# Second product of a feed-forward quarter issued in four pieces between the sections of the block products

## What was changed

On TensorE the four slot tiles of the second product of quarter u-1 are issued one behind each section of quarter u's block products (P1 and P5; P2 and P6; P7 and P3; P4). Number and shape of all matmuls stay. The first quarter step and the last second product of all stay in one piece. VectorE and ScalarE issue the splits in another order: those of quarter u's W2 at the start of its step where they stood at its end, W1's third group behind the second relu where it stood behind the fourth, and two of the four x groups likewise in the quarter before a new expert. `finish` is cut into four single tiles put between the other work of that step, and the count that frees y_ps is kept by tile.

```diff
-            def first_product(i, u):
-                new = u == QN
...
+            def first_and_fifth(i, u):
                 pe.wait_ge(s_w1lo, steps(i, u, len(GROUPS)) + 1)
...
-            def second_product(i, q):
-                pe.wait_ge(s_w2lo, steps(i, q + 1, 2))
-                if q == 0:
-                    pe.wait_ge(s_y, steps(i, 0, 1) + 1)
-                pe.wait_ge(s_accf, steps(i, q + 1, QF) + NT)
-                for s in range(SB):
-                    for jj in range(QF):
-                        for a, w in PARTS:
...
+            def second_product(i, q, s):
+
+                first, last_q = q % QN == 0, q % QN == QN - 1
+                if first:
+                    pe.wait_ge(s_y, steps(i, q, 1) + s + 1)
+                if s == 0:
+                    pe.wait_ge(s_w2lo, steps(i, q + 1, 2))
+                    pe.wait_ge(s_accf, steps(i, q + 1, QF) + NT)
+                for jj in range(QF):
+                    for a, w in PARTS:
...
+            def step(i, u):
+                first_and_fifth(i, u)
+                second_product(i, u - 1, 0)
+                second_and_sixth(i, u)
+                second_product(i, u - 1, 1)
+                seventh_and_third(i, u)
+                second_product(i, u - 1, 2)
+                fourth(i, u)
+                second_product(i, u - 1, 3)
...
             with pe.Fori(0, E - 1) as i:
-                for u in range(1, QN + 1):
-                    first_product(i, u)
-                    second_product(i, u - 1)
...
+                for u in range(2, QN + 2):
+                    step(i, u)
...
 # ScalarE
             def step(i, u, last=False):
                 copies(i, u)
-                relus_and_w1(i, u, not last)
-                if u == QN - 1 and not last:
-                    for grp in range(len(GROUPS)):
-                        split_x(i, grp)
                 for half in range(2):
                     split_w2(i, u, half)
+                relus_and_w1(i, u, not last)
...
 # VectorE
+            def step(i, u, last=False):
+                new, done = u == QN - 1 and not last, u == QN
+                for half in range(2):
+                    split_w2(i, u, half)
+                add_fifths(i, u)
+                if done:
+                    take_scale(i)
+                    finish(i, 0)
+                if not last:
+                    split_w1(i, u, 0)
+                    split_w1(i, u, 1)
                 dve.wait_ge(s_prod, event(i, u, P7A))
                 end_fourth(u, 0)
+                hidden_lo(i, u, 0)
                 dve.wait_ge(s_prod, event(i, u, P7B))
                 end_fourth(u, 1)
+                if done:
+                    finish(i, 1)
+                hidden_lo(i, u, 1)
+                if new:
+                    split_x(i, 0)
+                    split_x(i, 1)
+                elif not last:
+                    split_w1(i, u, 2)
+                if done:
+                    finish(i, 2)
+                hidden_lo(i, u, 2)
+                hidden_lo(i, u, 3)
+                if new:
+                    split_w1(i, u, 2)
                 if not last:
+                    split_w1(i, u, 3)
+                if new:
+                    split_x(i, 2)
+                    split_x(i, 3)
+                if done:
+                    finish(i, 3)
```

More of the change, by code:

```diff
@@ L548, in put_rows @@
             def put_rows(e, s):
-                pool.wait_ge(s_y, SB * e + s + 2)
+                pool.wait_ge(s_y, SB * (e + 1) + s + 1)
                 pool.indirect_dma_start(
@@ L730, in relus_and_w1 @@
             def relus_and_w1(i, u, more):
+                new = more and u == QN - 1
                 if more:
@@ L739, in relus_and_w1 @@
                 relu(i, u, 1)
+                if new:
+                    split_x(i, 0)
+                    split_x(i, 1)
+                elif more and u > 1:
+                    split_w1(i, u, 2)
                 act.wait_ge(s_prod, event(i, u, P4A))
@@ L743, in relus_and_w1 @@
                 relu(i, u, 3)
+                if new or u == 1:
+                    split_w1(i, u, 2)
                 if more:
-                    split_w1(i, u, 2)
                     split_w1(i, u, 3)
+                if new:
+                    split_x(i, 2)
+                    split_x(i, 3)
             act.wait_ge(s_tp, 2)
@@ L1066, in split_x, with take_scale @@
                                         ALU.subtract).then_inc(s_xelo, 1)
-            def finish(i):
-                dve.wait_ge(s_y, steps(i, 0, 1) + 1)
+            def take_scale(i):
+                dve.wait_ge(s_y, steps(i, 0, 1) + SB)
                 nc.vector.tensor_copy(p_cur[:, :], p_all[:, bass.ds(i, 1), :].rearrange("p o s -> p (o s)")
@@ L1073, in finish, with add_fifths @@
                 dve.wait_ge(s_xg, i * 64 + 64)
-                for s in range(SB):
[L1075 to L1079, removed]
+            def finish(i, s):
+                dve.wait_ge(s_f2, steps(i, 0, 1) + s + 1)
+                nc.vector.scalar_tensor_tensor(rows[:, 1, s, :], y_ps[:, s, :], p_cur[:, s:s + 1],
+                                               rows[:, 1, s, :], ALU.mult, ALU.add).then_inc(s_y, 1)
+            def add_fifths(i, u):
                 dve.wait_ge(s_copied, steps(i, u, 4) + 2)
@@ L1085, in adds, with second_step @@
                 add_fifth(u, 1)
+            def second_step():
+                add_fifths(0, 1)
+                dve.wait_ge(s_prod, event(0, 1, P7A))
+                end_fourth(1, 0)
+                split_w2(0, 0, 0)
+                dve.wait_ge(s_prod, event(0, 1, P7B))
+                end_fourth(1, 1)
+                split_w2(0, 0, 1)
+                split_w1(0, 1, 0)
+                for tile in range(QF):
+                    hidden_lo(0, 1, tile)
+                for grp in range(1, len(GROUPS)):
+                    split_w1(0, 1, grp)
+                for half in range(2):
+                    split_w2(0, 1, half)
@@ L1092, in adds @@
                 dve.wait_ge(s_prod, event(i, u, P7B))
                 end_fourth(u, 1)
[L1094 to L1100, removed]
-                if not last:
[L1102 to L1108, removed]
+                if done:
+                    finish(i, 1)
@@ L1143, in _ @@
             dve.wait_ge(s_x0t, 4)
-            dve.sem_inc(s_y, 1)
+            dve.sem_inc(s_y, SB)
             dve.sem_inc(s_xelo, 1)
-            adds(0, 1)
-            rest_of_step(0, 1)
+            second_step()
             make_tables()
@@ L1155, in _ @@
                             transpose_chunk(k)
-                    adds(i, u)
-                    rest_of_step(i, u)
+                    step(i, u)
                     if u == QN - 2:
@@ L1162, in _ @@
                             transpose_chunk(k)
-                    if u == QN:
-                        finish(i)
             for u in range(2, QN):
-                adds(E - 1, u, last=(u == QN - 1))
-                rest_of_step(E - 1, u, u == QN - 1)
-            finish(E - 1)
+                step(E - 1, u, u == QN - 1)
+            take_scale(E - 1)
+            for s in range(SB):
+                finish(E - 1, s)
         @block.tensor
@@ L1426, in first_quarter, with wait_x @@
                 multiply(P4, lower(0)[1][:, LEFT], 1).then_inc(s_prod, 1)
-            def first_product(i, u):
-                new = u == QN
-                def x_split(grp):
-                    if new:
-                        pe.wait_ge(s_xelo, steps(i, 0, 1) + grp + 2)
+            def wait_x(i, u, grp):
+                if u == QN:
+                    pe.wait_ge(s_xelo, steps(i, 0, 1) + grp + 2)
+            def first_and_fifth(i, u):
                 pe.wait_ge(s_w1lo, steps(i, u, len(GROUPS)) + 1)
-                x_split(0)
+                wait_x(i, u, 0)
                 pe.wait_ge(s_accf, steps(i, u, QF) + NT - 3)
@@ L1439, in first_product @@
                 pe.wait_ge(s_w1lo, steps(i, u, len(GROUPS)) + 2)
-                x_split(1)
+                wait_x(i, u, 1)
                 multiply(P5, lower(u)[0][:, RIGHT], 0).then_inc(s_prod, 1)
@@ L1444, in first_product, with second_and_sixth @@
                 multiply(P5, lower(u)[1][:, RIGHT], 1).then_inc(s_prod, 1)
+            def second_and_sixth(i, u):
                 pe.wait_ge(s_copied, steps(i, u, 4) + 2)
@@ L1450, in first_product, with seventh_and_third @@
                 multiply(P2, upper(u)[1][:, LEFT], 1).then_inc(s_prod, 1)
+            def seventh_and_third(i, u):
                 pe.wait_ge(s_w1lo, steps(i, u, len(GROUPS)) + 3)
-                x_split(2)
+                wait_x(i, u, 2)
                 pe.wait_ge(s_add, steps(i, u, 4) + 1)
                 multiply(P7, lower(u)[0][:, LEFT], 0).then_inc(s_prod, 1)
-                x_split(3)
+                wait_x(i, u, 3)
                 multiply(P3, upper(u)[0][:, RIGHT], 0).then_inc(s_prod, 1)
@@ L1459, in first_product, with fourth @@
```

(30 more changed lines are left out.)

## The program it belongs to

```python
h = jnp.einsum('bsd,bdh->bsh', x, W[cat_ids]) + b[cat_ids][:, None, :]
probs = softmax(h.reshape(t, d) @ Wr)                  # 4096 tokens, 8 experts
eidx = argmax(probs); p_tok = probs[eidx]              # rank in expert < 512 is kept
xe = h[dispatch]                                       # 8 x 512 x 512
hid = jnp.maximum(jnp.einsum('ecd,edf->ecf', xe, W1), 0.0)   # F = 2048
ye = jnp.einsum('ecf,efd->ecd', hid, W2) * p_tok
return x + scatter(ye)
```

## Where the time went without the edit

| | value |
|---|---|
| median of three runs | 806.08 us |
| profiled execution | 806.61 us, its span 804.8 us |
| PE busy | 790.8 us, 98% of the span, 5255 matmuls |
| DVE busy | 567.0 us, 70% |
| ACT busy | 350.7 us, 44% |
| POOL busy | 501.5 us, 62% |
| granted TensorE clock | 0.999 |
| chain that ended last | PE 82%: y_ps L1474 43%, acc_ps L1378 20%, tp_ps L1378 19% |

### Its profile

How to read it: one execution, slowest core, us unless ns; L and a number is a source line. 1 busy time by engine, 2 the same in 40 slices (tenths; PEclk the granted TensorE clock), 3 DMA queues, 4 the chain that set the end, 5 groups by cost and what they waited for, 6 DMA issues and landing times.

```text
span 804.8 us, 14176 instructions
## 1 busy us (share of the span) xinstructions
PE 790.8 (98%) x5255; PEld 702.8 (87%) x5255; DVE 567.0 (70%) x764; ACT 350.7 (44%) x541; POOL 501.5 (62%) x396
## 2 busy tenths in 40 slices
PE   8999988999999999999999999999999999999997
PEld 5778877899999999999999999999999999999996
DVE  5677898777855796479647964796588757786531
ACT  4322336446444544445444544454446444644420
POOL 1000147888587867788687868786868687816601
PEclk9999999999999999999999999999999999999999
DMA  8987633552544254535453354417441744242301
GB/s 272 362 300 276 232 123 131 196 156 96 189 159 152 87 172 167 169 104 176 162 163 117 119 215 150 142 59 267 143 156 52 247 145 130 100 160 96 123 1 53
DMA packets 61103, 127.20 MB, mean 158 GB/s; under 512 B 8310, under 2 KB 8310, under 8 KB 60562
## 3 DMA queue, kind: packets, MB, share of 16 engines
q1 hardware_dynamic: 47714, 95.19, 34.7%
q0 software_dynamic: 13216, 31.38, 11.7%
q10 hardware_dynamic: 144, 0.26, 0.1%
HBM read 110.13 MB, written 25.17 MB: 168 GB/s over the span
## 4 chain that ended last, share of the span: by engine, by line
PE 82%; DVE 2%; DMA 1%; ACT 0%; POOL 0%; issue 0%; POOLq 0%
PE y_ps L1474 43%; PE acc_ps L1378 20%; PE tp_ps L1378 19%; DMA early_rows<-h_rows,tok_all 1%; DVE x_split L1037 1%; DVE w_split L949 0%; DVE w_split L943 0%; DVE first_x_sums L1041 0%; ACT x_split L710 0%; POOL early_rows L520 0%; POOL out L550 0%; DVE acc_ps L1048 0%; DVE rows L1076 0%; PE y_ps L1354 0%; ACT turned L750 0%
## 5 line engine op out<-in xcount | busy, mean ns | idle before, releaser
L1474 PE MATMUL y_ps<-w_split,xt_split 128*128 128x512 f32 x1536 | 354.1, 390 | 1.1 <-DVE w_split L949 1.1
L1474 PEld LDWEIGHTS y_ps<-w_split,xt_split 128*128 128x128 f32 x1536 | 286.3, 188 | 59.5 <-issue 1.3
L1378 PE MATMUL tp_ps<-x_split,w_split 128*128 128x256 f32 x1344 | 185.4, 283 | 1.9 <-DVE x_split L1037 0.9
L1378 PE MATMUL acc_ps<-x_split,w_split 128*128 128x256 f32 x1344 | 185.1, 283 | 0.6 <-ACT acc_ps L756 0.3
L1378 PEld LDWEIGHTS tp_ps<-x_split,w_split 128*128 128x128 f32 x1344 | 172.6, 192 | 4.0 <-DVE x_split L1037 1.3
L1378 PEld LDWEIGHTS acc_ps<-x_split,w_split 128*128 128x128 f32 x1344 | 172.5, 192 | 2.5 <-issue 0.9
L534 POOL DMA_INDIRECT rows<-h_rows,idx_all x112 | 133.6, 1193 | 40.1 <-issue 29.7
L949 DVE TENSOR_TENSOR w_split<-stage,w_split 128x1024 fp32r<-128x1024 f32 x64 | 94.4, 1513 | 0.3 <-ACT w_split L659 0.3
L550 POOL DMA_INDIRECT out<-rows,put_all x32 | 31.9, 997 | 92.5 <-DVE rows L1076 86.9
L652 ACT ACTIVATE w_split<-stage 128x1024 fp32r<-128x1024 f32 x64 | 53.8, 840 | 67.3 <-PE acc_ps L1378 33.3
L491 POOL TENSOR_TENSOR w_sums<-stage 128x512 f32<-128x512 f32 x32 | 46.4, 1451 | 48.2 <-DVE w_split L943 33.4
(11 more groups left out here) (177 smaller groups left out, 865.2 us busy)
## 6 DMA issues: line engine op xcount, KB each, us to landing
stage<-w SPq DMA_DIRECT2D x64, 1024.0 KB, 5.2
b_rows<-x SPq DMA_DIRECT2D x8, 1024.0 KB
h_rows<-rows POOLq DMA_DIRECT2D x6, 1024.0 KB, 9.7
stage<-cond_wt SPq DMA_DIRECT2D x4, 1024.0 KB
x_more<-x_t SPq DMA_DIRECT2D x4, 1024.0 KB, 10.1
stage<-x_t SPq DMA_DIRECT2D x3, 1024.0 KB, 6.7
stage<-cond_w SPq DMA_DIRECT2D x3, 1024.0 KB, 9.4
h_rows<-rows SPq DMA_DIRECT2D x8, 256.0 KB, 2.2
```

The costliest lines, as they stand in the source:

```text
L1378: last = nc.tensor.matmul(out, w1s[wg][:, w, wb, k, f], xes[xg][:, a, xb, k, :], start=start and k == 0 and (w, a) == (HI, HI), stop=True, ...
L1474: last = nc.tensor.matmul(y_ps[:, s, :], hts[:, (q % 2) * QF + jj, a, s * P:(s + 1) * P], w2s[:, q % 2, w, jj, :], start=(q == 0 and jj == ...
```

## Measured

The edit hardly moved the run time (+0.19%).

The changed kernel takes 807.35 us (median of 39 runs, 806.7 to 808.82) where the kernel before took 805.77 us (39 runs): a ratio of 1.0019, 95% interval 1.0014 to 1.0024. It is 1.6 us slower, which is small but clear of the noise. One more execution of the changed kernel, of 811.56 us, is not among the 39. The profiled execution has a span of 806.2 us (before: 804.8).

The account below looks back on a forecast made before the run. The prediction took TensorE alone, never waiting, to bound the kernel where the change acts. With 0 removed and 0 added the span stays: 806.1 us, between 805.0 and 807.5 us.

Parts of the forecast that it names:

- the likeliest case: For the whole kernel: a time within 0.2% of the kernel before, given a chance of 0.70.
- TensorE alone bounds the kernel and does not wait: From 225 to 800 us: 0.0 us idle before all three matmul groups, 132 matmuls filling a 20.98 us step; removed 0.
- The switches should cost nothing, since 10.07 and 10.91 us are just counts times intervals: Each quarter's step: six more 256/512-column switches add 0; 84 block-product matmuls take 10.07 us, the second product's 48 take 10.91.
- VectorE's new order leaves 1 to 2 us to spare at the tightest place: Last P4 to P7 behind a new expert's quarter: TensorE has 13.9 us, VectorE's splits at most 11.4 plus small work.
- The fear: P7 waits about 0.5 us in two steps of each of seven experts: 813 us; slower by over 0.2%, chance 0.19.

## Review

### Why the prediction was right, and which step of it failed

The forecast was 806.1 us, within 805.0 to 807.5, with no measurable difference as the likeliest case. The measured 807.35 us (805.77 before, ratio 1.0019, 1.0014 to 1.0024) lies inside the range, by 0.15 us, and just inside the 0.2%, which its interval straddles. It is nevertheless a slowdown that repeats in every step, and the forecast held because the cost that it put at nothing is small, not because it was nothing: with twice as many stretches the kernel left the range, at 810.06 us.

**The main cause.** A stretch of 512-column matmuls between matmuls of 256 columns costs 20 ns beside its matmuls. The first five intervals are 233, 236, 228, 232 and 231 ns in place of 227, which adds 27 ns, and the intervals behind it give 7 ns back. The change makes four stretches a step of one: 3 x 20 ns = 0.06 us in each of 30 steps, 1.8 us. The trace shows it whole: 21.04 us a step for 20.98, and 653.26 us for TensorE's stream from the first second product on, for 651.46. Run with two stretches a step the kernel had steps of 21.00 us and took 806.11 us; with eight, 21.12 us and 810.06 us. With every matmul cut to 256 columns in the same alternation there was no long interval left (21.60 us, 180 x 120 ns). So the number of stretches sets the loss, and it is there only when the size changes.

**"TensorE alone bounds the kernel and does not wait" was right.** Idle time ahead of its matmuls between 225 and 800 us was 0.0 us before and is 0.0 us after. There was nothing for the interleaving to win: P7 started 0.8 us behind the fifth add before and 2.65 us behind it in most steps after, which is slack and no time. This held although VectorE (567 to 583 us busy) and GpSimd (501.5 to 516.1) got busier.

**"The switches should cost nothing, since 10.07 and 10.91 us are just counts times intervals" was wrong.** This is the step that failed. The forecast put the price of six more changes of size a step at nothing; it is 0.06 us a step. The interval of 227 ns had been got by dividing 10.91 us by 48, so multiplying it back proved nothing; the one entry of each stretch was inside it. Two stretches of different length were needed, and the chain of the kernel before had both: 48 matmuls in 10.91 us and, at its very end, 96 in one stretch in 21.80 us,

```profile
757.34 10.91 PE y_ps L1474 x48
778.32 21.80 PE y_ps L1474 x96
```

which is 0.02 us less than twice 10.91. From these alone: an entry of about 0.02 us, three more a step, 30 steps, 1.8 us, and a forecast of 807.6 us from the 805.8 of before. The chain prints hundredths, though, so this difference is only good to 0.015 us (0.5 to 3 us in all) and leaves out what the matmuls behind a stretch give back; that it meets 1.8 us is partly luck. The start times of the same trace settle it: 27.4 ns at each entry less 7.5 ns behind each end.

**"VectorE's new order leaves 1 to 2 us to spare at the tightest place" was right.** The fear was that the W2 splits, now ahead of the fifth adds and doubled in time beside GpSimd's sums, would hold up P7 (813 us). In the changed kernel, in a step behind a new expert's quarter (timeline: start us, us):

```profile
374.43 4.47 DVE L956 TENSOR_TENSOR w_split<-stage,w_split 128x1024 fp32r<-128x1024 f32 x2
...
378.83 0.42 DVE L1051 TENSOR_TENSOR acc_ps<-tp_ps,logits_t 128x256 f32<-128x256 f32 x1
```

The two splits did take 4.47 us, where an undisturbed pair takes 2.35. The first add ended at 379.25 and the first matmul of P7 started at 380.87: 1.6 us to spare (1.8 by the chain, which puts P7 at 381.04). It is the same in every such step, and no step of the loop has less, so the place was right too. The Trainium skill ("SBUF — State Buffer", section "SBUF: two separate sides") says that a VectorE instruction with two SBUF inputs and a GpSimd one that reads SBUF exclude each other for the whole instruction. The trace agrees in its sense: 4.47 us for 2.35, while the fifth adds, which read one operand from PSUM, took 0.42 to 0.43 us in the 38 of 60 cases that ran wholly beside a GpSimd sum.

**What the pieces are good for.** With the new order of the splits and the second product in one stretch again, P7 waited for the fifth add in all 30 steps, 54.7 us in total, and the kernel took 877.92 us. The pieces therefore do make room for two splits ahead of the adds. That room had no buyer here, for in the old order TensorE never waited for a split in these steps.

What stays open is why a change of size from 256 to 512 columns lengthens just the first five intervals; no run here looked inside them.

### What to carry to other kernels

When an engine's stream has no gaps, interleaving its work can gain nothing, and every change of instruction size may have a price; here 20 ns for each stretch, paid 90 times more. Get such a price from the start-to-start intervals at the borders in the trace before the change, or by comparing stretches of different length (48 against 96 matmuls here) where the digits suffice, never by multiplying back a mean that came from the same stretch. And trust the chain or the start times for this, not the busy time of a group, which grew by 14.2 us where the span grew by 1.4.

### What was not expected of the hardware

- TensorE's start-to-start interval of 512-column matmuls of this kind settles only after five intervals: 233, 236, 228, 232, 231, then 227 ns at a granted clock of 1.0; the first one behind them at 256 columns is short, 113 ns for 120. Stretches of 6, 12, 24 and 48 all show it within 2 ns.
- The Trainium skill ("TensorE: Matmul & The Clock Gate", section "Back-to-back issue gap") gives for isolated matmuls a gap of N / 2.4 + 2.5 ns at full clock, which makes 109 and 216 ns, and about 131 ns for 512 columns in a stream of weight loads and matmuls. Both kernels here, with a weight load for each matmul and operands written as fp32r, show 120 and 226.7 ns; the measurement decides. A sum by the page's per-matmul gaps alone would put no price on a border between sizes.
